# Indirect scatters and gathers paced to one an issue slot, and twelve sums inside the pair loop cut to ten

### Which function is being tuned?

```python
xn = _layernorm(x, axis=-1)
s = _L0_attn_ref(xn, ...)        # layernorm again, u = xn @ (Ws + Wi), h = tanh(h @ A.T + u_t),
                                 # (H @ Wo.T + bo) * sigmoid(xn @ Wg.T + bg) + residual
scores = sigmoid(xt @ gate_w.T)
_, idx = lax.top_k(scores + gate_b, 4)
w = 2.5 * normalised scores at idx
y = sum over the 4 chosen experts of w * (silu(gate) * up) @ w2_e.T
y = y + _silu_and_mul(xt @ w13_s.T) @ w2_s.T
g = _silu(y)
return x + s * g
```

### What does the change do?

In the head a scatter is allowed for every 1/1.15 head step, where it was 1/1.4, so that 48 scatters are tied to head steps and not 58; in the loop 1 scatter is allowed a half pair, where it was 1.4, with the half pair that a scatter may wait for held at 62 at most; gathers go from 1.3 to 1.1 a half pair, starting at the same half pair 74. The units summed inside the loop start at pairs 41, 44, 48, ... 73 (ten of them, 40/11 pairs apart), where twelve started at pairs 40, 43, 46, ... 76; six units are left to the tail, where it was four.

```diff
-    PER_HEAD_STEP, PER_HALF_SCATTER, PER_HALF_GATHER = 1.4, 1.4, 1.3
+    PER_HEAD_STEP, PER_HALF_SCATTER, PER_HALF_GATHER = 1.15, 1.0, 1.1
     HEAD_FREE = 3
     HEAD_SCATTERS = HEAD_FREE + int(HEAD_FIRST[NB] * PER_HEAD_STEP)
-    SCATTER_HALF, GATHER_HALF = 5, 74
+    SCATTER_HALF, LAST_SCATTER_HALF, GATHER_HALF = 5, 62, 74
...
-        UNIT_PAIR = tuple(40 + 10 * c // 3 for c in range(12))
+        UNIT_PAIR = tuple(41 + 40 * c // 11 for c in range(10))
...
                 elif i >= HEAD_SCATTERS:
-                    half_pair(SCATTER_HALF + int((i - HEAD_SCATTERS) / PER_HALF_SCATTER))
+                    half_pair(min(SCATTER_HALF + int((i - HEAD_SCATTERS) / PER_HALF_SCATTER), LAST_SCATTER_HALF))
```

### What does the profiler show before the change?

One profiled execution on the slowest core, in us unless ns is written; L12 is line 12 of the kernel. 1 busy time (PEld: TensorE's weight loads), 2 busy tenths in 40 slices (PEclk: granted clock), 3 DMA queues, 4 the chain that ended last, 5 costly groups with the idle time before them and its releaser, 6 DMA issues.

```text
span 432.3 us, 10554 instructions
## 1 busy us (share of the span) xinstructions
PE 320.4 (74%) x3287; PEld 262.0 (61%) x3287; DVE 315.1 (73%) x996; ACT 264.9 (61%) x486; POOL 269.6 (62%) x278
## 2 busy tenths in 40 slices
PE   0256278685948979987999999989989989995210
PEld 0154156463636868875889888777777778883100
DVE  3988989878782747675734467898899987776646
ACT  0763087964655647772878887777778767763100
POOL 2002437777877777773780057777777777777673
PEclk9996679898897989996999999999999999997555
DMA  7999549996555676884896879999999998987653
GB/s 224 317 332 335 194 133 352 353 361 214 175 187 198 203 252 214 255 246 144 278 299 213 273 244 341 349 306 353 341 313 340 363 292 286 334 253 233 189 150 110
DMA packets 93511, 114.04 MB, mean 264 GB/s; under 512 B 9873, under 2 KB 82834, under 8 KB 93458
## 3 DMA queue, kind: packets, MB, share of 16 engines
q1 hardware_dynamic: 79488, 79.19, 56.4%
q0 software_dynamic: 12288, 33.57, 23.7%
q10 hardware_dynamic: 1682, 0.59, 0.5%
HBM read 57.48 MB, written 55.84 MB: 262 GB/s over the span
## 4 chain that ended last, share of the span: by engine, by line
PE 37%; DVE 21%; issue 9%; ACT 3%; POOL 3%; DMA 2%; ACTq 1%; POOLq 0%; DVEq 0%
PE bank L854 16%; PE bank L876 8%; DVE xn_parts L1580 5%; PE bank L660 5%; PE bank L867 3%; POOL xn_parts L642 3%; DVE sh_silu L1543 3%; DVE sh_h L1535 2%; DVE xn_f L1529 2%; PE bank L952 2%; DVE mix_sb L1557 1%; ACT xn_f L1864 1%; DVE w_all L1287 1%; DMA y_slots<-y_ring 1%; PE bank L902 1%
## 5 line engine op out<-in xcount | busy, mean ns | idle before, releaser
L623 POOL DMA_INDIRECT x_slots<-xn_parts,slot_u x128 | 130.0, 1015 | 90.7 <-DVE slot_u L1258 36.1
L642 POOL DMA_INDIRECT xn_parts<-y_slots,slot_u x128 | 133.1, 1040 | 65.1 <-issue 31.7
L854 PE MATMUL bank<-w_all,xn_f 128*128 (+1 forms) x936 | 120.0, 279 | 9.1 <-ACT xn_f L1856 6.6
L854 PEld LDWEIGHTS bank<-w_all,xn_f 128*128 128x128 f16 x936 | 90.4, 101 | 24.5 <-issue 13.0
L1856 ACT ACTIVATE xn_f<-bank 128x1024 f16<-128x1024 f16 x78 | 79.3, 1018 | 0.9 <-PE bank L660 0.9
L1529 DVE SCALAR_TENSOR_TENSOR xn_f<-bank,xn_f 128x256 f32<-128x256 f32 x78 | 32.9, 422 | 63.1 <-ACT xn_f L1864 62.6
L876 PE MATMUL bank<-w_all,sh_silu 128*128 (+1 forms) x468 | 66.6, 279 | 0.9 <-ACT y_ring L1880 0.9
L1880 ACT ACTIVATE y_ring<-bank 128x512 f32<-128x512 f32 x78 | 46.6, 597 | 31.0 <-PE bank L876 28.2
L1864 ACT ACTIVATE xn_f<-bank 128x256 f32<-128x256 f32 x78 | 29.7, 380 | 36.0 <-PE bank L854 36.0
L660 PE MATMUL bank<-ident_h,w_stage 128*128 128x128 f16 x624 | 48.5, 222 | 0.5 <-DMA w_stage<-x_slots 0.5
L876 PEld LDWEIGHTS bank<-w_all,sh_silu 128*128 128x128 f16 x468 | 42.4, 99 | 7.1 <-issue 1.7
(11 more groups left out here) (216 smaller groups left out, 453.4 us busy)
## 6 DMA issues: line engine op xcount, KB each, us to landing
w_stage<-x_slots SPq DMA_DIRECT2D x78, 256.0 KB, 5.0
y_slots<-y_ring SPq DMA_DIRECT2D x78, 256.0 KB, 3.9
x_slots<-zero_h SPq DMA_DIRECT2D x11, 1024.0 KB, 9.0
x_ring<-in_x SPq DMA_DIRECT2D x32, 256.0 KB, 5.1
w_stage<-in_w13t SPq DMA_DIRECT2D x17, 256.0 KB
x_ring<-in_x SPq DMA_DIRECT2D x8, 512.0 KB, 7.9
out<-mix_sb SPq DMA_DIRECT2D x15, 256.0 KB
w_stage<-in_w2t SPq DMA_DIRECT2D x17, 128.0 KB
```

What stands on the lines that cost most here:

```text
L623: eng.indirect_dma_start(out=x_slots, out_offset=bass.IndirectOffsetOnAxis(ap=slot_u[:, n * TOPK + k:n * TOPK + k + 1], axis=0), in_=xn_pa ...
L642: eng.indirect_dma_start(out=fin_y[:, r, j, k, :], out_offset=None, in_=y_slots[0:2 * READY_PAIR[c] * P, :], in_offset=bass.IndirectOffset ...
L854: mm = eng.matmul(gu[:, j * 2 * F:(j + 1) * 2 * F], xg_T[:, n % 2, ((j * 2 + px) * KD + k) * P:((j * 2 + px) * KD + k + 1) * P], weights_o ...
```

### What were the times without the change?

| what | us or share |
|---|---|
| median of 3 runs | 433.81 |
| profiled execution, its own time | 434.11 |
| span of the profile | 432.3 |
| TensorE matmul busy | 320.4 (74%) |
| VectorE busy | 315.1 (73%) |
| ScalarE busy | 264.9 (61%) |
| GpSimd busy | 269.6 (62%) |
| 128 scatters (L623), mean of one | 1.015 |
| 128 gathers (L642), mean of one | 1.040 |

### What was predicted before the run?

The prediction took the loop of pairs to be bound by TensorE, 2.63 us a pair, as long as pages are in place. It summed 434 + 6 + 28 - 4 + 10 = 474, took 472 us for some overlap, range 457 to 484.

### Did it help?

New time over old: 1.0955, so slower.

The changed kernel takes 475.47 us (median of 9 runs, 473.63 to 477.54) where the kernel before took 433.97 on the same chips (10 runs): a ratio of 1.0955, with a 95% interval of 1.0928 to 1.0983. The span of its profiled execution is 474.7 us, 42.4 more than before.

The account below looks back on a forecast made before the run.

Parts of the forecast that it names:

- GpSimd was behind its gates before, and so the new gates bind: GpSimd's scatters: back to back, 1.27 us apart, until 194.83, so old gates mostly did not bind; the new ones do.
- A stall of 6 us at pair 16: TensorE at pair 16: scatter 79 waits for pair 14's up product; issue 1.0, landing 2, load 5.0, about 6 us stall.
- A stall of 28 us at pair 32, made of twenty scatters, landing and load: TensorE at pair 32: scatters 25 us, with 3 to land and 5 to load 33, less 5.3: 28 us.
- That the twenty are held for the transposes of pair 30: GpSimd in the loop: from scatter 108 on, all wait for half pair 62; twenty scatters then take 25 us.
- Two sums less in the loop give 4 us: Loop behind pair 32: two sums less gain 4 us, as loaded pairs run about 3.3 us and free ones 2.63.
- A tail longer by 10 us, because unit 13's gathers wait for unit 10's product: Tail: unit 10's product is made there, so one more unit of gathers, some 10 us, follows the last store.
- The way to the other side: Last 150 us: relieved DMA and VectorE save 25 us, head gains, pair 32's stall mostly hidden: about 428 us; faster 0.05.

### Why was the prediction right, and which terms were off?

The main cause: the new gates let the scatters go out slower than GpSimd can issue them, and two loads of pages that need all the scatters before them then wait: pair 16's needs the first 80 of the 128, pair 32's all of them. The last scatter was issued at 262.09 us instead of 223.38, and TensorE stood 25 us in front of pair 32. With only the scatters' constants changed the kernel took 465.6 us against 433.0, a ratio of 1.0755 of the 1.0955 in all.

The sum came within 2 us of the measured time in part by luck: its stall at pair 32 was 2.5 us too long, and the gain that it set against it 4.6 us too large.

**GpSimd was behind its gates before, and so the new gates bind.** Right. One scatter costs GpSimd 0.96 us and 0.30 to the next, 1.27 in all. The old gates let nearly all of them go at that rate: from about 60 to 195 us the longest pause was 0.90 us. The new ones left the engine idle: 131 us in front of the scatters instead of 91.

**A stall of 6 us at pair 16.** Right. Pair 15 to 16 took 10.0 us instead of 3.0; the pairs up to 31 won 1.4 of it back, and 5.3 us of delay were left there.

**A stall of 28 us at pair 32, made of twenty scatters, landing and load.** Right, and 2.5 us too large: it was 25.5. From the first to the last of the twenty passed 24.0 us, where 25 were summed. Landing took 2.4 us instead of 3, a term that no row ahead of the prediction gave, and the load 2.85 instead of the median of 5.0. That load ran while little else did: the DMA engines' share was 0.28 in the stall, against 0.80 from 229 to 240 us.

**That the twenty are held for the transposes of pair 30** is where the stall shows, and hardly what makes it. The first of them, at 238.05, stood 0.36 us, only 0.06 over the usual spacing, so the hold itself cost next to nothing: the pace up to it was too slow. With scatters 81 to 127 let go at once behind scatter 80, the kernel still took 467.9 us and pair 31 to 32 still 17.6. At 192 us there were 47 more to issue at 1.27 us, or 60 us of work, and only some 45 us until the last had to go out if TensorE was not to wait (pair 32 would have been copied at 243, less 1.0 for its transposes, 2.85 for the load and 2.4 to land). So the delay was made earlier, by both constants. The head's lower pace moves ten scatters, 12.7 us of GpSimd's time, behind the head: the loop's gates first let a scatter go at nearly the same time in both kernels, but 61 were out by then before, and 51 after. The rows are of before and of after:

```profile
133.73 0.96 POOL L623 DMA_INDIRECT x_slots<-xn_parts,slot_u  x1 [0.90 <-PE bank L854]
```

```profile
133.48 0.96 POOL L623 DMA_INDIRECT x_slots<-xn_parts,slot_u  x1 [9.09 <-PE bank L854]
```

From there to scatter 80 the loop's lower pace, with the first stall in it, added the rest: it went out at 192.28 instead of 157.84. With the loop's pace alone put back the changed kernel took 452.7 us, with the head's pace alone put back 457.8.

**Two sums less in the loop give 4 us.** Too large: from pair 32 to 77 the changed kernel lost 0.6 us. Pairs 33 to 77 took 142.1 us instead of 143.4, a gain of 1.3, and pair 32 to 33 gave back 2.0. The estimate put the whole difference between a loaded pair (3.3 us) and a free one (2.63) down to the sums. The 2.0 us are the clock's: within the stall, with no work for TensorE, its granted clock fell from 1.00 to 0.50 (from 2.4 to 1.2 GHz), and it was back at 1.00 by 274 us. The rows are windows of the changed kernel (busy us and instructions of TensorE, its weight loads, VectorE, ScalarE and GpSimd, then granted clock, DMA share, GB/s):

```profile
229.00:240.00 11.00, 11.00 (x128) 10.15 (x127) 4.82 (x14) 9.06 (x17) 8.18 (x9) 1.00 0.80 262
248.00:256.00 8.00, 0.00 (x0) 0.00 (x0) 0.00 (x0) 0.00 (x0) 5.99 (x7) 0.50 0.28 98
268.00:270.00 2.00, 2.00 (x14) 1.56 (x13) 0.00 (x0) 1.02 (x1) 0.00 (x0) 0.50 1.01 348
274.00:276.00 2.00, 2.00 (x27) 1.86 (x25) 1.08 (x3) 1.56 (x5) 0.00 (x0) 1.00 0.99 258
```

Behind the transposes of pair 32 TensorE does the up products of pair 31, and these twelve, the first behind the stall, took 2.56 us; the next twelve, pair 32's, took 1.31. With the four transposes and six down products between them (0.43 and 1.11 us against 0.22 and 0.66) that is 1.9 of the 2.0 us. The Trainium skill, TensorE: Matmul & The Clock Gate, Part 1, says that the array's clock is gated to half, 1.2 GHz, when it has been idle, and goes back to 2.4 when it is busy; 2.56 against 1.31 agrees.

**A tail longer by 10 us, because unit 13's gathers wait for unit 10's product.** (A unit is eight gathers, brought into a ring of three rooms.) The size was right (10.9), and that was luck: the step was wrong. In the changed kernel that product is done at 432.69, and the gather it lets go is issued at 436.59, behind others that go back to back:

```profile
432.00 0.69 DVE L1616 TENSOR_TENSOR mix_sb<-xn_parts,mix_sb 128x512 f32<-128x512 f32 x1
```

```profile
413.35 0.94 POOL L642 DMA_INDIRECT xn_parts<-y_slots,slot_u  x1 [0.86 <-PE bank L660]
...
436.59 1.42 POOL L642 DMA_INDIRECT xn_parts<-y_slots,slot_u  x1 [0.30 <-issue]
```

What binds is the pace. At 1.1 a half pair, GpSimd waits for TensorE for the last time at 413.35, for the transposes of the last pair but one, and 40 gathers are left then, which go out with no further wait until 466.88. With the pace of 1.1 alone the kernel before took 442.2 us and its tail, from pair 77 to the end, grew by 7.9 us; with the new sums alone 440.5, and the tail grew by 7.4. In that run the rooms were the wait, 12.8 us of it in all, so the predicted step holds at the old pace of gathers and not at the new. Together the two cost 3.0 us more than the pace alone, and not the sum of both: gathers that are late hardly wait for rooms (2.6 us in all with the pace alone, none in the changed kernel). Nor did the last pair's store hold them: unit 14's first gather, which waited 2.3 us for it before, went out at 447.12 after the usual 0.30. The 3.0 us are the gathers' own: the forty took 53.5 us from the first to the last against 50.5 with the pace alone. Why they took longer is not shown.

**The way to the other side**, some 428 us, was that fewer transfers beside the pairs would let them run faster. No run showed it: pairs 41 to 73 took 107.8 us in the changed kernel and 109.0 before, and the gain is there with the sums moved alone (107.7), not with the slower gathers alone (108.9).

### What carries over to other kernels?

A gate that hardly binds can hide how little time is to spare: before slowing an engine's issue to the pace of another, count what it has to issue up to each point where all of it must be done. Here the last of 128 scatters went out at 223.38 before, and by the times to land and to load that the changed kernel showed (2.4 and 2.85 us) that was some 8 us before TensorE came to pair 32. The new gates made 41 us more of idle time in front of the scatters, and TensorE's waits for pages grew by 34 us. Look for the place where work was allowed to slip, not only for the one where it is waited for: letting go the last scatters took 10.6 us off a stall of 25.5 and some 8 off the time, while restoring either pace earlier took 18 to 23 off the time.

### What did the runs show of the hardware?

An indirect transfer cost GpSimd the same 0.96 us and 0.30 between two, whether they were packed or spread out: spreading them made them hardly cheaper (mean of a scatter 1.015 us before, 1.000 after; of a gather 1.040 and 1.039). The load of 256 KB took 2.85 us from issue to landing when TensorE stood, and 2.75 in the run whose last scatters were let go at once, against a median of 5.0 over the kernel before. After a stall of 25 us, in which the granted clock fell to 0.50, TensorE's next twelve up products took 2.56 us, and the twelve after them 1.31.
